# Half-height score stacks and 32-row score tiles in a four-layer transformer on eight cores

**Trace summary.** One profiled execution on the slowest core, in us unless ns is written; L12 is line 12 of the kernel. 1 busy time (PEld: TensorE's weight loads), 2 busy tenths in 40 slices (PEclk: granted clock), 3 DMA queues, 4 the chain that ended last, 5 costly groups with the idle time before them and its releaser, 6 DMA issues.

```text
span 462.7 us, 7986 instructions; the slowest of 8 cores (456.1 to 462.7 us)
## 1 busy us (share of the span) xinstructions
PE 387.2 (84%) x2667; PEld 291.4 (63%) x2667; DVE 309.9 (67%) x965; ACT 238.7 (52%) x471; POOL 165.0 (36%) x192
## 2 busy tenths in 40 slices
PE   2899698844679998999979999978989959956867
PEld 2656475422459996779766765644989836534567
DVE  2278448799987687763887883496677398233534
ACT  1487565544354325747446667846443615762541
POOL 4000469469771107972000002273153900046030
PEclk9999889886589999999979999999999978995979
DMA  7898206530002104307610000030032650000000
GB/s 183 219 265 264 98 1 143 155 94 1 1 2 52 65 0 121 73 2 194 195 49 3 4 4 4 1 114 1 8 108 76 220 150 4 3 0 1 1 1 24
DMA packets 24387, 33.59 MB, mean 73 GB/s; under 512 B 2118, under 2 KB 19739, under 8 KB 24091
## 3 DMA queue, kind: packets, MB, share of 16 engines
q1 hardware_dynamic: 24301, 33.05, 25.8%
q10 hardware_dynamic: 46, 0.02, 0.0%
HBM read 29.80 MB, written 3.27 MB: 71 GB/s over the span
## 4 chain that ended last, share of the span: by engine, by line
PE 63%; DVE 21%; POOL 5%; issue 4%; ACT 3%; DMA 3%; SPq 1%; DVEq 0%; ACTq 0%; POOLq 0%
PE pad L1740 9%; PE pad L1717 8%; PE pad L1590 7%; PE pad L1638 7%; PE pad L1817 6%; PE pad L1831 5%; DVE rk L1330 5%; PE pad L1798 5%; PE pad L1646 3%; DVE nm L1494 3%; DVE top L1325 3%; PE pad L1779 3%; DMA rows<-in_L_xcond_b_so 3%; PE pad L1668 2%; DVE ht L1353 2%
## 5 line engine op out<-in xcount | busy, mean ns | idle before, releaser
L1267 ACT ACTIVATE pr<-pad 128x512 f32<-128x512 f32 x96 | 52.8, 599 | 35.9 <-PE pad L1817 35.6
L1494 DVE TENSOR_REDUCE nm<-pad 128x1 f32<-128x512 f32 x96 | 60.4, 678 | 8.5 <-PE pad L1798 8.3
L1016 POOL TENSOR_SCALAR rstd<-mv 128x1 f32<-128x1 f32 x36 | 8.5, 236 | 135.3 <-DVE mv L1348 133.5
L1101 POOL TENSOR_TENSOR wL<-wM,wH 128x1024 fp32r<-128x1024 f32 x14 | 33.2, 2370 | 60.0 <-ACT wH L1238 59.8
L1817 PE MATMUL pad<-Qs,Ks 128*128 128x256 f32 x192 | 42.4, 316 | 0.0
L1817 PEld LDWEIGHTS pad<-Qs,Ks 128*128 128x128 f32 x192 | 35.0, 205 | 11.6 <-issue 3.0
L1798 PE MATMUL pad<-Ks,Qs 128*128 128x512 f32 x96 | 41.5, 459 | 0.3
L1646 PE MATMUL pad<-ident,pr 128*128 128x128 f32 x176 | 29.4, 307 | 14.5 <-POOL pr L1095 12.6
L1590 PE MATMUL pad<-hT,wA 128*128 128x256 f32 (+1 forms) x152 | 37.6, 404 | 1.8 <-DMA rows<-in_L_xcond_b_so 1.7
L1435 DVE TENSOR_REDUCE mx<-pad 128x8 f32<-128x512 f32 (+1 forms) x36 | 24.6, 684 | 19.4 <-PE pad L1638 19.2
L1187 ACT ACTIVATE pr<-pr 128x512 f32<-128x512 f32 x44 | 27.4, 626 | 18.4 <-DVE pr L1440 17.0
(11 more groups left out here) (144 smaller groups left out, 922.7 us busy)
## 6 DMA issues: line engine op xcount, KB each, us to landing
wM<-in_L_xcond_w_m SPq DMA_DIRECT2D x1, 2048.0 KB, 17.5
wM<-in_L_xcond_W_mlp SPq DMA_DIRECT2D x2, 1024.0 KB, 8.5
stack_keys<-k_parts SPq DMA_DIRECT2D x16, 128.0 KB, 3.9
Ks<-stack_keys SPq DMA_DIRECT2D x16, 128.0 KB, 3.1
wM<-in_L_xcond_fc_w SPq DMA_DIRECT2D x2, 1024.0 KB, 8.3
mod_early<-in_L_xcond_w_ada SPq DMA_DIRECT2D x1, 1792.0 KB, 17.4
Qs<-stack_queries SPq DMA_DIRECT2D x12, 128.0 KB, 2.9
wM<-in_L_xcond_w_m SPq DMA_DIRECT2D x1, 1024.0 KB, 19.4
```

Of the source, the lines that this page charges most:

```text
L1101: gp.tensor_tensor(wL[:, a_:b_], wM[:, a_:b_], wH[:, a_:b_].bitcast(F32), ALU.subtract) \
L1267: act.activation(pr[:, pr_slot[who], :], whole(bank_of[who]), ACT.Exp, scale=SCALE) \
L1494: dve.tensor_reduce(nm[:, n % 2, e:e + 1], whole(bank_of[what, si, u, g, e]), AX.X, ALU.max, negate=True).then_inc(vector.sem, vector.mark ...
```

**Old kernel.**

| what | value |
|---|---|
| time, median of 3 runs | 468.16 us (466.91 to 494.03) |
| profiled execution, span of the slowest core (core 6) | 462.7 us |
| spans of the eight cores | 456.1 to 462.7 us |
| mean granted TensorE clock of the dies | 0.926 and 0.923 |
| TensorE busy | 387.2 us, 84% |
| VectorE busy | 309.9 us, 67% |
| ScalarE busy | 238.7 us, 52% |
| GpSimd busy | 165.0 us, 36% |
| chain that ended last | TensorE 63%, VectorE 21%, GpSimd 5%, issue 4%, ScalarE 3%, DMA 3% |

**Reference program.**

```python
# layer 0: attention in windows of 128 rows, top-16 cross attention to 64 context rows, SwiGLU
h = self_attn_windows(ln(x) * (1 + m[1]) + m[0]); x = x + h * m[2]
scores = einsum('bqhd,bkhd->bhqk', q, k) / sqrt(D)
top_s, top_i = top_k(scores, 16);  attn = softmax(top_s)          # cross attention of layer 0
x = x + (einsum('bhqk,bhqkd->bqhd', attn, v[top_i]) @ w_co + b_co) * m[5]
x = x + (silu(h @ w1a) * (h @ w1b) @ w_m2 + b_m2) * m[8]          # h: normed and modulated x
# layer 1: cross attention, both sides modulated
x = x + softmax(q @ k.T / sqrt(D)) @ v @ Wp + bp
# layers 2 and 3: full attention over 512 rows, cross attention, GELU
x = x + gate_a * (softmax(q @ k.T / sqrt(D)) @ v @ W_proj + b_proj)
x = x + softmax(qc @ kc.T / sqrt(D)) @ vc @ W_cproj + b_cproj
x = x + gate_m * (gelu(h @ W1 + b1) @ W2 + b2)
```

**Modification.**

- In full attention a head's stack has 48 rows of parts (and two of maxima); two heads share the 128 partitions, one in rows 0 to 49 and one in rows 64 to 113, and their products are issued one behind the other. All stacks are gathered by selector products on chip; the stores and loads through DRAM and the clearing of the stacks are gone. The maxima go from on-chip memory to the stacks in one transfer.
- In windows and cross attention the scores come from products whose operands have 32 rows (two heads), four of them issued one behind the other into four banks. The keys are zeroed for two heads, not eight. In the windows, ScalarE subtracts the maximum inside the exponential, head by head.
- cross0 works on tiles of 128 rows from its projection on; self3 no longer is in the list that `cuts` reads, where it had no effect.
- The gate of an attention stage is multiplied into its output weights (GpSimd) and no longer into its output (VectorE). Gates and modulation rows are made on chip, not through DRAM.
- Weights are packed on the host with one contiguous row for each partition, and the loads of a stage have three semaphores where they had one.
- Products of the identity with itself, are issued ahead of listed instructions (`KEEP_BUSY`). The numbers that order the schedule (`AHEAD` and its kin) are other ones.

The core of the diff:

```diff
-PICKED = GROUPS // CH
+SIDES = 2
+PAIRS = GH // SIDES
+SIDE = P // SIDES
+STACK = 3 * D
+MR = STACK + 2
...
+BY_TILE = ("cross0", "cross3", "mlp3")
...
-    return TT if site["name"] in ONE_LANE and site["kind"] != "full" else 1
+    return TT if site["name"] in BY_TILE else 1
...
+KEEP_BUSY = {("out", "cross0", 0, 0): 1, ("probs", "cross0", 0, 0, 2): 7, ("probs", "cross0", 0, 1, 1): 10,
+             ("q", "cross0", 1, 1): 2, ("q", "cross0", 1): 3, ("raw", "cross0", 1, 0): 4,
...
-                    w(pl["qkv"], a[s["wqkv"]].rearrange("(c p) n -> p c n", p=P))
-                    row(pl["vrow"], a[s["bqkv"]][2 * C:3 * C])
+                    w(load_in[i], pl["qkv"], a[s["wqkv"]])
+                    row(load_v[i], pl["vrow"], a[s["bqkv"]][2 * C:3 * C])
...
-                if what == "stack":
-                    u, g = k
...
                 if what == "maxima rows":
                     u, g = k
                     n = core_units(s).index((u, g))
-                    sp.wait_ge(vector.sem, vector.at(("max low", name, u, g)))
-                    if n >= 2:
-                        v, f = core_units(s)[n - 2]
-                        sp.wait_ge(load_max[v][f].sem, load_max[v][f].at(name))
-                    sp.dma_start(nm_dram[n % 2].rearrange("s (r q) -> r s q", q=P), nmT[:, n % 2]) \
-                        .then_inc(max_out.sem, max_out.mark((name, u, g)))
-                    sp.wait_ge(max_out.sem, max_out.at((name, u, g)))
-                    sp.wait_ge(tensor.sem, tensor.at(("maxima", name, u, g, GH * TT - 1)))
-                    sp.dma_start(Qs[STACK:MR, g, :, u * L:(u + 1) * L].bitcast(F32),
-                                 nm_dram[n % 2].rearrange("s (h q) -> s h q", h=GH)) \
-                        .then_inc(load_max[u][g].sem, load_max[u][g].mark(name))
+                    sp.wait_ge(scalar.sem, scalar.at(("maxima turned", name, u, g)))
+                    for r in range(SIDES):
+                        rows_ = slice(r * GH * TT, (r + 1) * GH * TT)
+                        sp.dma_start(Qs[r * SIDE + STACK:r * SIDE + MR, g, u].rearrange("s j q -> s (j q)").bitcast(F32),
+                                     nmT[rows_, n % 2, :]) \
+                            .then_inc(load_max[u][g].sem, load_max[u][g].mark((name, r)))
...
+                if what == "gate weights":
+                    w = place[name]["o"]
+                    gp.wait_ge(load_o[si].sem, load_o[si].at((name, LOADS[kind][2] - 1)))
+                    gp.wait_ge(scalar.sem, scalar.at(("gate", s["gate"])))
+                    gp.tensor_tensor(w, w, gates[:, GATES.index(s["gate"]), :].unsqueeze(1).broadcast_to([P, CH, C]),
+                                     ALU.mult).then_inc(pool.sem, pool.mark(("gate weights", name)))
+                if what == "selectors":
...
-                    act.wait_ge(pool.sem, pool.at("mask"))
+                    act.wait_ge(pool.sem, pool.at("row mask"))
                     act.wait_ge(scalar.sem, scalar.at(("k", name, k[0], 0, CH - 1)))
-                    for h in range(HC):
-                        act.activation(kd[k[0]][:, 1, h, :], kT[:, k[0], 1, :], ACT.Copy, scale=mask[:, h:h + 1]) \
+                    for h in range(HR):
+                        act.activation(kd[k[0]][:, 1, h, :], kT[:, k[0], 1, :], ACT.Copy,
+                                       scale=row_mask[:, h:h + 1]) \
...
+                    if kind == "win":
+                        slot, nk, b = pr_slot[unit], KEYS[kind], bank_of["scores", *unit]
+                        act.wait_ge(vector.sem, vector.at(("max", unit)))
+                        for h in range(BANK // nk):
+                            hs = slice(h * nk, (h + 1) * nk)
+                            i = act.activation(pr[:, slot, hs], whole(b)[:, hs], ACT.Exp, bias=mx[:, slot, h:h + 1])
+                        i.then_inc(scalar.sem, scalar.mark(("exp", unit)))
+                        continue
...
                 if what == "gather":
-                    u, w, j = k
+                    u, w, g = k
                     act.wait_ge(vector.sem, vector.all_of(("x", last_mlp(si), v, t) for v in range(LANES)
                                                             for t in range(TT)))
-                    act.wait_ge(tensor.sem, tensor.at(("gathered", name, u, w, j)))
-                    g, h = divmod(j, GH)
-                    act.activation((Qs if w == "q" else Ks)[0:STACK, g, h:h + 2, u * L:(u + 1) * L],
-                                   cols(bank_of[what, si, *k], 2)[0:STACK], ACT.Copy) \
-                        .then_inc(scalar.sem, scalar.mark(("gathered", name, u, w, j)))
+                    act.wait_ge(tensor.sem, tensor.at(("gathered", name, u, w, g)))
+                    dst, src = Qs[:, g, u] if w == "q" else Ks[:, g, :, u * L:(u + 1) * L], cols(bank_of[what, si, *k], PAIRS)
+                    if w == "q":
+                        i = act.activation(dst, src, ACT.Copy)
+                    else:
+                        act.wait_ge(pool.sem, pool.at(f"max rows {2 * SIDES}"))
+                        i = act.activation(dst, src, ACT.Identity, bias=max_rows[:, 0:1])
+                    i.then_inc(scalar.sem, scalar.mark(("gathered", name, u, w, g)))
...
-                    dve.tensor_reduce(mx[:, slot, 0:nh], scores_, AX.X, ALU.max) \
-                        .then_inc(vector.sem, vector.mark(("max", unit)))
                     if before["pr", unit]:
                         dve.wait_ge(tensor.sem, tensor.at(pr_read(before["pr", unit])))
+                    dve.tensor_reduce(mx[:, slot, 0:nh], scores_, AX.X, ALU.max, negate=kind == "win") \
+                        .then_inc(vector.sem, vector.mark(("max", unit)))
+                    if kind == "win":
+                        continue
...
+            def keep_busy(bank, n):
+                for _ in range(n):
+                    mm(whole(bank)[:, 0:P], ident[:, :], ident[:, :], start=True, stop=True)
...
-                if what == "scores":
-                    u, t, part = k
-                    b, nk = bank_of["scores", *unit], KEYS[kind]
-                    claim([b], (scalar, ("copied", unit)) if kind == "topk" else (vector, ("shifted", unit)))
-                    pe.wait_ge(scalar.sem, scalar.at(("q", name, u, t * cuts(s) // TT, CH - 1)))
-                    h = part * BANK // nk
-                    c = h // HC
+                if what == "raw":
+                    u, t = k
+                    for p_ in [p_ for p_ in units(si, u) if p_[2] == t]:
+                        for who in banks_of(p_):
+                            claim([bank_of[who]],
+                                  (scalar, ("copied", p_)) if kind == "topk" else
+                                  (scalar, ("exp", p_)) if kind == "win" else (vector, ("shifted", p_)))
                     if kind == "win":
-                        blocks = scalar if c else vector
-                        pe.wait_ge(blocks.sem, blocks.at(("blocks", name, u, c, HC - 1)))
-                        rhs = kd[u][:, c, h % HC:h % HC + BANK // nk, t * P:(t + 1) * P]
-                        o = whole(b).rearrange("p (h k) -> p h k", k=nk)
+                        pe.wait_ge(scalar.sem, scalar.at(("q", name, u, 0, CH - 1)))
+                        pe.wait_ge(vector.sem, vector.at(("blocks", name, u, 0, HR - 1)))
+                        pe.wait_ge(scalar.sem, scalar.at(("blocks", name, u, 1, HR - 1)))
+                        ts = slice(t * P, (t + 1) * P)
+                        for c in range(CH):
+                            for i in range(ROW_TILES):
+                                rs_, into = slice(i * ROW_TILE, (i + 1) * ROW_TILE), whole(bank_of["scores", si, u, t, i])
+                                done = mm(into[:, c * HR * P:(c + 1) * HR * P].rearrange("p (h k) -> p h k", k=P),
+                                          qT[rs_, u, c, ts], kd[u][rs_, c, :, ts], start=True, stop=True)
+                                if c == CH - 1:
+                                    done.then_inc(tensor.sem, tensor.mark(("scores", (si, u, t, i))))
                     else:
                         pe.wait_ge(vector.sem, vector.at(("ctx blocks", name, CH - 1)))
-                        rhs, o = kc[:, c].rearrange("p h k -> p (h k)"), whole(b)
-                    i = mm(o, qT[:, u, c, t * P:(t + 1) * P], rhs, start=True, stop=True)
-                    i.then_inc(tensor.sem, tensor.mark(("scores", unit)))
+                        last = (1 if kind == "topk" else TT) * CH - 1
+                        for z in [t] if kind == "topk" else range(TT):
+                            pe.wait_ge(scalar.sem, scalar.at(("q", name, u, z * cuts(s) // TT, CH - 1)))
+                            for c in range(CH):
+                                for i in range(ROW_TILES):
+                                    rs_, n = slice(i * ROW_TILE, (i + 1) * ROW_TILE), c if kind == "topk" else z * CH + c
```

(128 more changed lines are left out.)

716 lines of the change are left out of this document (356 added, 360 removed), and 14 rows, old and new, of tables (AHEAD_BY_STAGE, KEEP_BUSY).

**Predicted.** TensorE was taken to bound 16.3 to 50 us and VectorE's top-16 selection 87 to 131 us; gains of 25, 3, 10, 14 and 4 sum to 56, so 468 - 56 = 412 us, 8 times in 10 between 392 and 437.

**Effect.** The kernel now needs 4.7% less time.

The changed kernel takes 448.39 us (median of 6 runs, 442.68 to 456.97), and the kernel before took 468.9 us beside it. The ratio is 0.9527 (95% interval 0.9434 to 0.9619): about 22 us are gone, where 56 were forecast.

A forecast was written before the change was run, and what follows sets the result against it.

The forecast's parts named there:

- 52 us of structural gains: All forecast terms but the clock's: 25 to the end of cross0, 3 at the start, 10 later cross attentions, 14 full attention.
- "4" for the clock: Granted clock, 0.69 to 0.86 between 50 and 131 us: denser work and identity products may give back 4 us.
- 25 us by the end of cross0: Windows and cross0: shorter score products, less VectorE work and selection by tile in its gaps end cross0 near 105 us.
- the 28 forecast for the start and cross0: Kernel up to cross0's end: 25 us from windows and tile-wise selection, about 3 from contiguous weights and split semaphores.
- the forecast was about 4: Windows: if products on 32 rows run together, the score products shrink from 14.7 us of TensorE to about 4.
- the rival, no overlap: Score products on different rows don't overlap: TensorE pays about 15 us more in windows, 25 in all; about 485 us; slower 0.03.
- The subtraction was on the path: Windows: the subtraction leaves VectorE, 11.1 us of its work, counted within the 25 us to cross0's end.
- The maxima did stay on VectorE: Full attention: 96 maxima of 678 ns, 60.4 us, stay on VectorE, so only 14 us were counted there.
- full attention (with cross1 ahead of self2): Full attention: 14 us gained from lighter TensorE work and the stack's transfers and clears being gone.
- later cross attentions: The three cross attentions after cross0: 3 to 4 us each from the same score products, 10 in all.
- the 24 forecast: Behind mlp0: 14 us in full attention and 10 in the three later cross attentions.
- the 3 us forecast for the start: Kernel start, where TensorE waits for DMA: contiguous weights and split semaphores gain about 3 us.

**Why the prediction had the direction and missed the size.**

**The main cause of the measured gain is the part given the smallest term, the identity products (products that compute nothing), because they kept TensorE at 2.4 GHz for longer.** The kernel took 448.39 us in place of 468.9 (ratio 0.9527, about 22 us). With every identity product left out and all else as changed, it took 465.78 us, ratio 1.000 (0.9954 to 1.0047). So all of the gain by the ratio, 17 us by the medians, comes or goes with 163 products, 54.0 us of TensorE's time on the profiled core; on core 3 the mean granted clock was 0.964 with them and 0.912 without. The prediction had put "4" for the clock. What they would do in the kernel before, without the other changes, was not run.

**The step that failed first: 52 us of structural gains were added up as if the clock stayed.** The change takes TensorE work away (the two score products of full attention alone went from 84.1 to 46.1 us), and with less to do TensorE fell to 1.2 GHz more often: the mean granted clock was 0.919 to 0.933 on the cores before, and 0.862 to 0.916 after the change without identity products (two of the eight cores, at 0.867, also had a long stretch at 0.81). On core 3, which had no such stretch, the structural changes alone gained 16.2 us of the 52 (461.3 to 445.1), and the identity products another 16.6 (to 428.5); its mean clock was 0.925, then 0.912, then 0.964. In the same execution without identity products core 4 sat at 1.2 GHz from 230 to 288 us, ran 325 records of products where its neighbour ran 513, and ended at 463.1 us against 446.6. The metric is the slowest core, so one such core is enough: five of the others had gained about 15 us, the metric nothing.

The Trainium skill, on its page "TensorE: Matmul & The Clock Gate", section "What's actually happening", says that the throttled clock is the default and that activity releases it. That the clock fell where TensorE got lighter agrees. The 58 us at 0.50, with TensorE busy for 56.72 of them by the records, show that a busy share in the profile does not tell which level is granted.

**The second failed step: 25 us by the end of cross0.** The forecast had the tile-wise selection fill VectorE's gaps ahead of it, so that cross0 would end near 105 us, 25 us sooner; that counted from 131 us, where VectorE's busiest stretch ended, but cross0's last update of x came later. On core 3 cross0 ended 18.7 us sooner (144.6 to 125.9), of which the windows made 14.7, and at mlp0's end 12.4 us were left of the 28 forecast for the start and cross0. The selection did not fill the gaps; it still is one block, only sooner: its first and last MAX8 on the scores start at 65.3 and 100.0 us, where they started at 84.5 and 121.4. One tile of 128 rows had left the windows at 41.7 us, the other three at 59.3 to 62.1. The early one waited: its scores need the keys of the context, whose product stands in TensorE's order behind the output of the last windows and ran at 61.5 us, though the context that it reads was there at 41.9. Meanwhile VectorE was idle for 8.8 us in a row. The timeline of core 3:

```profile
41.11 0.76 ACT L1114 ACTIVATE cT<-pad 128x128 f32<-128x128 f32 x2
41.26 0.42 DVE L1326 TENSOR_TENSOR x<-x,pad 128x256 f32<-128x256 f32 x1 [4.41 <-PE pad L1809]
54.78 0.26 DVE L1489 RECIPROCAL rs<-pad 128x16 f32<-128x16 f32 x1 [8.76 <-PE pad L1741]
61.46 1.00 PE L1656 MATMUL pad<-cT,wA 128*128 128x64 f32 x8
63.86 0.73 PE L1694 MATMUL pad<-kc,qT 32*128 32x128 f32 x16
```

Then 7 us more were lost ahead of mlp0. Its first product reads the high part of the modulated x (`hH`), and the kernel makes it wait for the last copy of mlp0's weights (`wL`, on GpSimd). Before the change that copy was long done; in the new order it came last. Changed kernel, core 3:

```profile
116.48 1.02 ACT L1116 ACTIVATE hH<-pad,modT 128x256 fp32r<-128x256 f32 x2 [0.52 <-POOL modT L1079]
122.70 2.35 POOL L1101 TENSOR_TENSOR wL<-wM,wH 128x1024 fp32r<-128x1024 f32 x1
126.04 1.08 PE L1662 MATMUL pad<-wA,cT 128*128 128x256 f32 x4
126.77 0.58 PE L1782 MATMUL pad<-hH,wL 128*128 128x256 f32 x2
```

Kernel before, core 3:

```profile
83.85 2.35 POOL L1101 TENSOR_TENSOR wL<-wM,wH 128x1024 fp32r<-128x1024 f32 x1
134.46 1.02 ACT L1116 ACTIVATE hH<-pad,modT 128x256 fp32r<-128x256 f32 x2 [1.99 <-PE pad L1567]
137.53 0.51 PE L1717 MATMUL pad<-hH,wL 128*128 128x256 f32 x2
```

| us | before, core 3 | changed, core 3 | changed, cross0 by the lane, core 0 |
|---|---|---|---|
| first MAX8 of the selection | 84.5 | 65.3 | 74.4 |
| `hH` ready | 135.5 | 117.5 | 125.8 |
| last copy of mlp0's weights done | 86.2 | 125.1 | 81.4 |
| first product of mlp0 | 137.5 | 126.8 | 127.8 |

So the first product came 2.0 us after `hH` before and 9.3 us after it now: until 125.1 us the copy held it, and in TensorE's order the output of cross0's last tile and products of cross1's context stand ahead of it, to 126.8 us. With cross0 by the lane the scheduler put the copies early again, and the product came 2.1 us after `hH`. (No run moved the copies or the context's keys alone, so what either is worth in the time is not shown.)

**What was right.** Products on different rows share the array: the window scores went from 14.7 to 4.6 us, the forecast was about 4. With 128 rows in the same products the kernel took 27 us more (17 on its fastest core), so the rival, no overlap, was rightly given little; its price, 15 us more for the window scores, was too high, since these products took 14.6 us, as much as the kernel before. The subtraction was on the path: with it back on VectorE the kernel took 4 us more in the median (452.34) and 6 on the fastest core, even though the exponentials that replace it take 6.7 us more of ScalarE. The maxima did stay on VectorE (60.4 to 59.8 us).

The forecast against core 3, which was never granted 0.81, by stage ends; gains in us:

| part | forecast | without identity products | changed kernel |
|---|---|---|---|
| to the end of mlp0 | 28 | 5.2 | 12.4 |
| full attention (with cross1 ahead of self2) | 14 | 4.3 + 2.4 | 7.8 + 4.7 |
| later cross attentions | 10 for three | 5.6 + 1.1 for two | 5.3 + 4.1 for two |
| mlp2 and mlp3 | 0 | -3.7 + 1.3 | -3.7 + 2.2 |
| clock | 4 | none | 16.6, inside the above |
| sum | 56 | 16.2 | 32.8 |

Behind mlp0 the changed kernel gained 20.4 us of the 24 forecast, but only with the identity products; the structural changes that the 24 were meant for gave 11.0. So that they came out near the forecast is in part luck. In mlp0 itself 6.3 us were lost, as told above, and in mlp2 3.7 us, with and without identity products, which was not traced to a cause. Of the 3 us forecast for the start, half is there without identity products: the first projection product came at 15.6 us before, at 13.9 without them and at 10.9 with them. What the packed weights and the moved gates are worth alone was not run.

**From 33 us on that core to 22 in the metric.** Four of the eight cores of the profiled execution were granted 0.81 from 17 to 181 us and ended between 440.4 and 446.6 us, against 428.5 to 438.8 for the others. It doesn't need the identity products: with all of them left out two cores were granted 0.81 from 319 us to the end. Why it sets in where it does is open.

**What to carry to other kernels.**

Before adding up the savings of a change that makes TensorE lighter, read the granted clock of the stages it touches, and price them at 1.2 GHz too: a saved product can be given back by the clock, and where the slowest of several cores counts, one core that falls is enough. When filler products come with a change, measure the change without them first, since without them nothing was gained here (465.78 us, ratio 1.000). And a stage that starts sooner helps only as far as the other work ahead of its successor moves with it: look for what the next stage's first product waits for, also when a scheduler made the order, as with the weight copies that came at 125 us in place of 86.

**What the runs showed of the hardware.**

- A core stayed at 1.2 GHz for 58 us while its records show TensorE busy for 56.72 of them; its neighbours, with the same program and order, came back to 2.4 GHz after 7 to 10 us.
- A granted clock of 0.81 came on some cores for about 160 us (17 to 181 us in one run, 136 to 296 in another), or set in between 317 and 331 us and lasted to the end or nearly so. The Trainium skill's page "TensorE: Matmul & The Clock Gate", section "Seeing it yourself", describes a peak-current limit of 13/16 that holds a whole die. The size agrees with the rows' 0.81; the extent does not always: cores 0 and 1 had 0.80 and 0.79 as their mean from 136 to 296 us where cores 2 and 3 of the same die had 0.96.
- Sixty-four records of 32-row products on 256 columns took 4.6 us, and 14.6 us with 128 rows, though the mean of one was 399 and 382 ns: the length of one record does not show how many run together, the group's busy time does.
